# Products without a use on TensorE ahead of each tile's transposes in three combinations, and eight more ahead of two attentions' first tile

## The chip, the cores and the metric

One core of one Trainium2 chip runs the whole program. The metric is device time in microseconds (us), the median of several executions. Lower is better. All arithmetic is float32.

## The reference: what is computed

The reference is a vision tower on 1024 tokens (16 images of 64 patches) with 192 features. Four layers follow each other, each a token mixer and a feed-forward part with a layer norm ahead of it:

```
h = tokens(x)
h = h + attn0(norm(h));  h = h + moe0(norm(h))     # 16 experts, 3 picks
h = h + attn1(norm(h));  h = h + moe1(norm(h))     # 12 heads of 16; 16 experts, top 2
h = h + attn2(norm(h));  h = h + moe2(norm(h))     # 5x5 neighbourhood, 4 heads; 32 experts, top 2
h = h + mixer(norm(h));  h = h + kan(norm(h))
```

For this case three places matter: the end of each mixture of experts, where a token's expert outputs are weighted by its gates and added to `h`, which is then normalised and transposed for the next mixer; the two attentions `attn1` and `attn2`, a softmax over 192 keys per head and group; and what TensorE does first after each combination. The added products enter no output.

## The kernel before, in words

The stages run one after another. Each is a block in which every engine has its own hand-written list of instructions, with semaphores between them; a block ends when all engines are through with their lists, so work that ends last in a block moves the next block. Tokens are kept as eight tiles of 128 (`NT` = 8). TensorE is PE below.

**The combination** (`combine_stage`, L1096, run for `m0`, `m1` and `m2` with norms n2, n4 and n6). SP loads the gathered expert outputs, a tile each. In `m0` and `m1` PE first turns the gates (L1120) and multiplies them by the expert biases (L1128), one product of 16 rows by 192 columns for each tile, and DVE adds these to `h` (L1164). Then DVE walks over the tiles: for each it adds the picks (L1170), takes the statistics (L168, L188, L190), and three tiles later normalises (L203), for which POOL has meanwhile made the inverse root (L218). In `m2` a second root (L224) and a scaling (L212) follow. PE waits for each normalised tile and turns it in two transposes (L239, called from `norm.pe`), and ACT copies them out of PSUM (L272, or L276 and L278 in `m2`). PE may be two tiles ahead of ACT, since the transposes use banks 2 and 3 in turn. DVE and POOL never wait for PE after the bias products; ACT does.

**What follows each combination.** After `m0`: the query products of `attn1` (L522, L524), twelve products of 512 columns. After `m1`: the first layer of `attn2` (L678, L679), four of them, then a chain of smaller layers. After `m2`: the mixer's first products (L1753), four, and then a long row of others.

**The attentions** (`windowed_attention`, L383, called for `a1` and `a2`). PE's list is: scores of tiles 0 and 1; then for each t: scores of tile t+2, the products without a use (`idle_products`, L425 to L427: two of 256 columns of the identity by constants into bank 7, read by nobody), six transposes of tile t's probabilities (L414, which wait for ACT's exponentials, L486) and the product of tile t-1 (L585 in `a1`; L769, L771, L772 in `a2`). DVE scales the scores and takes maxima (L456, L459), POOL subtracts them (L474). The scores of a tile have to wait until DVE has read those of the tile before.

```
score(0)
score(1)
for t in range(NT + 1):
    if t + 2 < NT:
        score(t + 2)
    idle_products()
    if t < NT:
        turn(t)
    if t:
        product(t - 1)
```

A float32 product is two records in the trace; a transpose is one.

Of the kernel before, what the change touches and what calls it, by code (L numbers as in the profile page):

```python
# [23 lines left out]
HALF = 512  # L24
# [35 lines left out]
def sems(nc, ctx, prefix, *names):  # L60

    handles = [ctx.enter_context(nc.semaphore(f"{prefix}_{n}")) for n in names]

    def clear():
        for handle in handles:
            nc.gpsimd.sem_clear(handle)

    if prefix not in ("m0", "m1", "m2"):
        ctx.callback(clear)
    return handles  # L70
# [312 lines left out]
def windowed_attention(nc, T, name, score_products, scale, bias, heads, width, context_products, ctxs):  # L383

    W, CHUNKS = 192, 6
    keys = 4 * W // heads
    with ExitStack() as ctx:  # L390
        sb = lambda n, s: ctx.enter_context(nc.sbuf_tensor(f"{name}_{n}", s, F32))
        logit = sb("logit", [P, 2, 4, W])
        shifted = sb("shifted", [P, 2, 4 * W])
        prob = sb("prob", [P, 2, CHUNKS, P])
        probT = sb("probT", [P, 2, CHUNKS, P])
        top = sb("top", [P, NT, heads])
        inv = sb("inv", [P, NT, heads])
        s_c, s_s, s_l, s_m, s_sh, s_e, s_t, s_pT, s_o, s_a = sems(
            nc, ctx, name, "chain", "scores", "logits", "maxima", "shifted", "exps", "transposed", "probT",
            "products", "contexts")  # L400
        with nc.Block() as block:
            @block.tensor
            def _(pe):
                def score(t):
                    if t:
                        pe.wait_ge(s_l, t)
                    score_products(pe, t).then_inc(s_s, 1)

                def turn(t):
                    pe.wait_ge(s_e, t + 1)  # L410
                    if t:
                        pe.wait_ge(s_pT, 2 * t)
                    for b in range(CHUNKS):
                        mm = pe.transpose(T.ps[:, 4 + b // 3, (b % 3) * P:(b % 3 + 1) * P], prob[:, t % 2, b, :],  # L414
                                          T.ident)
                        if b % 3 == 2:
                            mm.then_inc(s_t, 1)

                def product(t):
                    if t:  # L420
                        pe.wait_ge(s_a, t)
                    pe.wait_ge(s_pT, 2 * (t + 1))
                    context_products(pe, t, 6, probT[:, t % 2, :, :]).then_inc(s_o, 1)

                def idle_products():  # L425
                    for n in range(2):
                        pe.matmul(T.ps[:, 7, 0:2 * P], T.ident, T.consts[:, 0:2 * P], start=True, stop=True)  # L427

                score(0)
                score(1)  # L430
                for t in range(NT + 1):
                    if t + 2 < NT:
                        score(t + 2)
                    idle_products()
                    if t < NT:
                        turn(t)
                    if t:
                        product(t - 1)

            @block.vector  # L440
            def _(dve):
                chain = Chain(dve, s_c)

                def context(t):
                    dve.wait_ge(s_o, t + 1)
                    o = T.ps[:, 6, 0:heads * (width + 1)].rearrange("p (h d) -> p h d", h=heads)
                    chain(dve.reciprocal(inv[:, t, :], o[:, :, width]))
                    dve.tensor_tensor(ctxs[:, t, :].rearrange("p (h d) -> p h d", h=heads), o[:, :, 0:width],
                                      inv[:, t, :].unsqueeze(2).to_broadcast([P, heads, width]),
                                      ALU.mult).then_inc(s_a, 1)  # L450

                for t in range(NT):
                    dve.wait_ge(s_s, t + 1)
                    if t >= 2:
                        dve.wait_ge(s_sh, t - 1)
                    dve.scalar_tensor_tensor(logit[:, t % 2, :, :], T.ps[:, 0:4, 0:W], scale, bias(t),  # L456
                                             ALU.mult, ALU.add).then_inc(s_l, 1)
                    dve.wait_ge(s_l, t + 1)
                    dve.tensor_reduce(top[:, t, :],  # L459
                                      logit[:, t % 2, :, :].rearrange("p g k -> p (g k)")  # L460
                                      .rearrange("p (h k) -> p h k", h=heads), AX_X, ALU.max).then_inc(s_m, 1)
                    if t >= 3:
                        context(t - 3)
                for t in range(NT - 3, NT):
                    context(t)
                dve.wait_ge(s_a, NT)

            @block.gpsimd
            def _(pool):
                for t in range(NT):  # L470
                    pool.wait_ge(s_m, t + 1)
                    if t >= 2:
                        pool.wait_ge(s_e, t - 1)
                    pool.tensor_tensor(shifted[:, t % 2, :].rearrange("p (h k) -> p h k", h=heads),  # L474
                                       logit[:, t % 2, :, :].rearrange("p g k -> p (g k)")
                                       .rearrange("p (h k) -> p h k", h=heads),
                                       top[:, t, :].unsqueeze(2).to_broadcast([P, heads, keys]),
                                       ALU.subtract).then_inc(s_sh, 1)

            @block.scalar  # L480
            def _(act):
                def exps(t):
                    act.wait_ge(s_sh, t + 1)
                    if t >= 2:
                        act.wait_ge(s_t, 2 * (t - 1))
                    act.activation(prob[:, t % 2, :, :].rearrange("p b k -> p (b k)"), shifted[:, t % 2, :],  # L486
                                   ACT.Exp).then_inc(s_e, 1)

                exps(0)
                for t in range(NT):  # L490
                    if t + 1 < NT:
                        exps(t + 1)
                    if t >= 2:
                        act.wait_ge(s_o, t - 1)
                    for q in range(2):
                        act.wait_ge(s_t, 2 * t + q + 1)
                        act.activation(probT[:, t % 2, 3 * q:3 * q + 3, :].rearrange("p b k -> p (b k)"),
                                       T.ps[:, 4 + q, 0:3 * P], ACT.Copy).then_inc(s_pT, 1)
# [597 lines left out]
def combine_stage(nc, T, m, norm_name, plus_x, bias=None, rms_weight=None):  # L1096

    E = m.E
    with ExitStack() as ctx:
# [7 lines left out]
        with nc.Block() as block:  # L1107
            @block.sync
            def _(sp):
                rows = T.rows_y[U * P:U * P + m.stride * N_TOK, :].rearrange("(t p k) d -> p t k d", p=P, k=m.stride)  # L1110
                for t in range(NT):
                    sp.dma_start(y[:, t, :, :], rows[:, t, 0:m.C, :]).then_inc(m.s_gathered[t], 16)
                    if t == 0 and bias is not None:
                        sp.dma_start(b[:, :], bias).then_inc(s_b, 16)

            @block.tensor
            def _(pe):
                if bias is not None:
                    for t in range(NT):
                        mm = pe.transpose(T.ps[0:E, t // 4, (t % 4) * P:(t % 4 + 1) * P], m.gates[:, t, :], T.ident)  # L1120
                        if t % 4 == 3:
                            mm.then_inc(s_tp, 1)
                    pe.wait_ge(s_b, 16)
                    for t in range(NT):
                        pe.wait_ge(s_gT, t // 4 + 1)
                        if t >= 4:
                            pe.wait_ge(s_h, t - 3)
                        pe.matmul(T.ps[:, 4 + t % 4, 0:D], gatesT[:, t * P:(t + 1) * P], b[:, :],  # L1128
                                  start=True, stop=True).then_inc(s_bm, 1)
                for t in range(NT):  # L1130
                    norm.pe(pe, t)
                norm.pe_end(pe)

# [1437 lines left out]
```

## Time and profile before

| | us |
|---|---|
| median of 3 executions | 1497.73 |
| lowest and highest | 1493.59, 1498.34 |
| profiled execution, its own time | 1497.64 |
| span of its trace, first to last instruction | 1495.7 |
| PE busy | 1228.0 (82%) |
| DVE busy | 674.3 (45%) |
| ACT busy | 448.3 (30%) |
| mean granted TensorE clock | 0.865 |

The 1.9 us between the profiled execution's time and its span lie outside the trace. Busy shares are means over stages with different limits: in the combinations DVE is busy and PE mostly waits; in the attentions PE is busy nearly all the time. The granted clock is given as a share of 2.4 GHz, and 0.50 stands for 1.2 GHz.

### The profile page before, as it was taken

Reading aid. Unit: us, or ns where it says so; the run is one execution under the profiler, and the core shown is the slowest. Engines: PE = TensorE matmul, PEld = TensorE weight load, DVE = VectorE, ACT = ScalarE, POOL = GpSimd, SP = SyncE. Lnnn points to the kernel's source line nnn. Section 1 sums busy time; section 2 is a strip of 40 time slices with the busy share of each in tenths; the row PEclk is TensorE's granted clock in tenths of the full one; section 3 lists DMA queues with packets and bytes.
Section 4 is the critical chain, followed back from the end, with each engine's and each line's share of the span. In section 5 each row is a group of like instructions: output and inputs, shape, how many; then the busy total and the mean of one; then the engine's idle time right before and its main releaser. Section 6 shows DMA issues by size and latency. Waiting matters only on the chain. (4 is left out here: it accounts for less than half of the span.)

```text
span 1495.7 us, 23332 instructions
## 1 busy us (share of the span) xinstructions
PE 1228.0 (82%) x7464; PEld 955.8 (64%) x7464; DVE 674.3 (45%) x1808; ACT 448.3 (30%) x1059; POOL 266.3 (18%) x307
## 2 busy tenths in 40 slices
PE   6847996584499769628999998395887999999998
PEld 5625775274489727518999998053655444479998
DVE  3453663656011255441111111577334643669990
ACT  1313453141133224203233232134033413335530
POOL 1124453133222213140111111411201000000000
PEclk8867998686599958658999999597688999999999
DMA  7622885001589510064878773113002121212221
GB/s 240 202 85 91 243 267 177 1 3 45 175 264 289 182 51 1 1 218 141 270 247 273 268 248 148 43 29 56 3 1 85 57 85 60 74 64 85 70 79 43
DMA packets 85690, 185.51 MB, mean 124 GB/s; under 512 B 17383, under 2 KB 49355, under 8 KB 79342
## 3 DMA queue, kind: packets, MB, share of 16 engines
q1 hardware_dynamic: 78078, 168.42, 35.7%
q0 software_dynamic: 7104, 14.56, 2.8%
q10 hardware_dynamic: 432, 1.57, 0.3%
q8 instruction: 42, 0.69, 0.2%
q14 instruction: 34, 0.28, 0.1%
HBM read 159.29 MB, written 25.21 MB: 123 GB/s over the span
## 5 line engine op out<-in xcount | busy, mean ns | idle before, releaser
L2306 PE MATMUL ps<-kan_basis,kan_w 128*128 128x512 f32 x384 | 166.9, 598 | 8.9 <-DVE kan_basis L2286 8.9
L2314 PEld LDWEIGHTS ps<-kan_w,kan_basis 128*128 128x128 f32 x1024 | 166.4, 190 | 1.1 <-issue 1.1
L2314 PE MATMUL ps<-kan_w,kan_basis 128*128 128x192 f32 x1024 | 166.8, 326 | 0.3 <-DVE kan_basis L2286 0.3
L2286 DVE SCALAR_TENSOR_TENSOR kan_basis<-kan_knot,kan_spline 128x1024 f32<-128x1024 f32 (+1 forms) x112 | 106.9, 989 | 76.3 <-PE ps L2306 72.0
L2306 PEld LDWEIGHTS ps<-kan_basis,kan_w 128*128 128x128 f32 x384 | 73.7, 192 | 101.7 <-issue 101.7
L1435 PE MATMUL ps<-m_h,m2e_w 128*128 128x128 f32 x1152 | 132.4, 276 | 4.3 <-issue 3.8
L1435 PEld LDWEIGHTS ps<-m_h,m2e_w 128*128 128x128 f32 x1152 | 130.5, 192 | 6.7 <-issue 5.9
L1274 DVE COPY m2e_xsT<-ps 128x128 f32<-128x128 f32 x36 | 10.2, 283 | 173.8 <-PE ps L1263 173.8
L1465 ACT ACTIVATE m_h<-ps,m2e_w 128x128 f32<-128x128 f32 x144 | 41.2, 369 | 135.3 <-PE ps L1435 135.3
L1291 POOL DMA_INDIRECT rows_y_out<-m2e_y,m2e_y_at x36 | 34.6, 960 | 234.0 <-DVE m2e_y L1286 228.5
L218 POOL TENSOR_TENSOR n_rstd<-n_var,power 128x1 f32<-128x1 f32 x64 | 38.3, 600 | 209.1 <-DVE n_var L190 209.1
L1090 POOL DMA_INDIRECT slots_x_out<-xn,m_slots x56 | 61.1, 1091 | 79.4 <-DVE m_slots L1029 63.3
L2223 ACT ACTIVATE kan_near<-kan_dist 128x1024 f32<-128x1024 f32 (+1 forms) x28 | 24.5, 876 | 141.0 <-DVE kan_dist L2257 141.0
L1389 ACT ACTIVATE m_h<-ps,m1e_w 128x128 f32<-128x128 f32 x144 | 38.5, 400 | 74.5 <-PE ps L1340 74.5
L239 PE MATMUL ps<-consts,xn 128*96 128x128 f32 x96 | 28.3, 404 | 37.8 <-DVE xn L203 37.8
L1458 ACT ACTIVATE m_h<-ps,m2e_w 128x128 f32<-128x128 f32 x144 | 39.2, 383 | 38.0 <-PE ps L1340 38.0
L1381 PE MATMUL ps<-m1e_w,m_h 128*128 128x192 f32 x288 | 48.7, 326 | 0.0
L272 ACT ACTIVATE x<-ps 96x256 f32<-96x256 f32 x48 | 18.3, 380 | 101.2 <-PE ps L239 101.1
L1381 PEld LDWEIGHTS ps<-m1e_w,m_h 128*128 128x128 f32 x288 | 46.5, 190 | 0.1
L239 PEld LDWEIGHTS ps<-consts,xn 128*96 128x96 f32 x96 | 12.7, 181 | 49.9 <-DVE xn L203 46.9
L1335 PE MATMUL ps<-m1e_xsT,m1e_w 128*128 128x128 f32 x288 | 37.8, 293 | 7.3 <-issue 3.5
L1335 PEld LDWEIGHTS ps<-m1e_xsT,m1e_w 128*128 128x128 f32 x288 | 36.9, 208 | 8.2 <-issue 6.8
(498 smaller groups left out, 2308.7 us busy)
## 6 DMA issues: line engine op xcount, KB each, us to landing
m2e_w<-in_e_w SPq DMA_DIRECT2D x36, 1154.0 KB, 7.5
m1e_w<-in_e_w SPq DMA_DIRECT2D x24, 576.0 KB, 5.5
kan_w<-in_kan_w SPq DMA_DIRECT2D x12, 1024.0 KB, 4.9
kan_w<-in_kan_w SPq DMA_DIRECT2D x16, 768.0 KB, 4.2
m0e_w<-in_e_w SPq DMA_DIRECT2D x32, 336.0 KB, 4.1
m0e_w<-in_e_w SPq DMA_DIRECT2D x32, 291.0 KB, 3.8
m1e_w<-in_e_w SPq DMA_DIRECT2D x24, 387.0 KB, 4.6
m2e_w<-in_e_w SPq DMA_DIRECT2D x36, 258.0 KB, 2.7
```

The costliest lines, as they stand in the source:

```text
L218: pool.tensor_tensor(self.rstd[:, t:t + 1], self.var[:, t:t + 1], power, ALU.pow).then_inc(self.s_rstd, 1)
L239: mm = pe.transpose(T.ps[0:DC, bank, col + c * P:col + (c + 1) * P], src[:, t, c * DC:(c + 1) * DC], T.ident)
L1090: pool.indirect_dma_start(T.slots_x, bass.IndirectOffsetOnAxis(m.slots[:, k, t:t + 1], 0), T.xn[:, t, :], None).then_inc(m.s_scattered, 16)
L1335: pe.matmul(out(u, j), w1[:, u, j * P:(j + 1) * P], xsT[:, u, 0, :], start=starts_bank(j), stop=False)
L1381: mm = pe.matmul(out, h1[:, u, j * P:(j + 1) * P], w2[:, u, j * D:(j + 1) * D], start=(j == 0), stop=(j == FC - 1))
L1389: act.activation(h1[:, u, j * P:(j + 1) * P], layer1_out(u, j), ACT.Gelu, bias=w1[:, u, F + j:F + j + 1]).then_inc(s_g, 1)
L1435: mm = pe.matmul(out, w23[:, u, k * F + j * P:k * F + (j + 1) * P], h1[:, u, k * P:(k + 1) * P], start=(k == 0), stop=(k == FC - 1))
L1458: act.activation(h1[:, u, j * P:(j + 1) * P], layer1_out(u, j), ACT.Gelu, bias=w1[:, u, F + j:F + j + 1]).then_inc(s_g1, 1)
L1465: act.activation(h2[:, u, j * P:(j + 1) * P], T.ps[:, 4 * (u % 2) + 2, j * P:(j + 1) * P], ACT.Gelu, bias=w23[:, u, B2 + j:B2 + j + 1]).th ...
L2286: dve.scalar_tensor_tensor(basis[:, b % RING, 0:n], knot[:, u, 0:n], ROUND + k, spline[:, u, 0:n], ALU.is_equal, ALU.mult).then_inc(s_basi ...
L2306: mm = pe.matmul(T.ps[:, 4 * half + j, :], w[:, i % WRING, k * HID + j * P:k * HID + (j + 1) * P], basis[:, b % RING, 0:HALF], start=start ...
L2314: mm = pe.matmul(T.ps[:, 4 * half + t, 0:D], basis[:, b % RING, c * HALF + t * P:c * HALF + (t + 1) * P], w[:, i % WRING, (2 * k + c) * D: ...
```

## The change

`idle_products` takes a count: ten at t = 0, two for every other t, in both attentions. And in the combination PE does two products of 512 columns, identity by constants, into bank 0, ahead of each tile's wait and transposes. They write a part of bank 0 that nobody reads after them, and use constants that lie in SBUF from the start; nothing else waits for them.

```diff
-                def idle_products():
-                    for n in range(2):
+                def idle_products(count):
+                    for n in range(count):
                         pe.matmul(T.ps[:, 7, 0:2 * P], T.ident, T.consts[:, 0:2 * P], start=True, stop=True)
...
-                    idle_products()
+                    idle_products(2 if t else 10)
...
                 for t in range(NT):
+                    for n in range(2):
+                        pe.matmul(T.ps[:, 0, :], T.ident, T.consts[:, 0:HALF], start=True, stop=True)
                     norm.pe(pe, t)
                 norm.pe_end(pe)
```

PE's list in the combination after `m0`, before the change (L239 are the eight tiles' transposes, L1128 the bias products, L522 the next stage):

```order
L1128 MATMUL ps<-m0c_b,m0c_gatesT 128x192 x8
L239 MATMUL ps<-consts,xn 96x128 x16
L1107 UNCONDITIONAL_BRANCH
L515 UNCONDITIONAL_BRANCH
L522 MATMUL ps<-x,a_w 128x512
```

And with it, to the third tile:

```order
L1128 MATMUL ps<-m0c_b,m0c_gatesT 128x192 x8
L1132 MATMUL ps<-consts 128x512 x2
L239 MATMUL ps<-consts,xn 96x128 x2
L1132 MATMUL ps<-consts 128x512 x2
L239 MATMUL ps<-consts,xn 96x128 x2
L1132 MATMUL ps<-consts 128x512 x2
L239 MATMUL ps<-consts,xn 96x128 x2
```

The two new products stand between one tile's transposes and the next one's, seven times in each combination, and once ahead of the first.

PE's list in `attn1`, before the change (L578 scores, L414 the transposes of the first tile):

```order
L578 MATMUL ps<-a_qT 64x64 x72
L427 MATMUL ps<-consts 128x256 x2
L414 MATMUL ps<-consts,a_prob 128x128 x6
L578 MATMUL ps<-a_qT 64x64 x24
L427 MATMUL ps<-consts 128x256 x2
L414 MATMUL ps<-consts,a_prob 128x128 x6
```

And with it:

```order
L578 MATMUL ps<-a_qT 64x64 x72
L427 MATMUL ps<-consts 128x256 x10
L414 MATMUL ps<-consts,a_prob 128x128 x6
L578 MATMUL ps<-a_qT 64x64 x24
L427 MATMUL ps<-consts 128x256 x2
L414 MATMUL ps<-consts,a_prob 128x128 x6
```

Only the first group grows, from two products to ten. No other engine's list changes.

## Rows read from the trace of the kernel before

**Rows 1.** The page: engines' busy time, and the granted clock in 40 slices
```profile
PE 1228.0 (82%) x7464; PEld 955.8 (64%) x7464; DVE 674.3 (45%) x1808; ACT 448.3 (30%) x1059; POOL 266.3 (18%) x307
PEclk8867998686599958658999999597688999999999
```

**Rows 2.** Busy time by stretch; PEclk is the granted clock
```profile
core 0: us, PE busy (x) PEld busy (x) DVE busy (x) ACT busy (x) POOL busy (x), PEclk, DMA share, GB/s
256.60:262.20 5.60, 5.48 (x16) 4.98 (x16) 2.50 (x7) 0.00 (x0) 0.00 (x0) 0.50 0.85 296
282.50:287.90 5.40, 5.34 (x7) 2.27 (x8) 3.05 (x3) 0.60 (x1) 0.00 (x0) 0.50 0.00 2
305.00:315.10 10.10, 9.07 (x126) 7.25 (x128) 5.75 (x7) 4.29 (x8) 5.89 (x4) 0.50 0.01 2
543.80:550.40 6.60, 6.53 (x8) 2.07 (x8) 1.58 (x5) 0.59 (x1) 0.00 (x0) 0.50 0.48 179
567.70:578.00 10.30, 7.16 (x42) 4.93 (x42) 6.57 (x10) 3.68 (x8) 3.63 (x3) 0.50 0.01 2
616.00:628.00 12.00, 11.08 (x51) 10.12 (x50) 5.20 (x22) 2.66 (x7) 3.03 (x5) 0.50 0.00 0
965.00:970.80 5.80, 5.73 (x8) 0.96 (x8) 3.72 (x3) 0.59 (x1) 4.91 (x13) 0.52 0.01 3
```

**Rows 3.** PE in order of time, combination after m0: start, length, idle before
```profile
270.34 0.66 PE L239 MATMUL ps<-consts,xn 128*96 128x128 f32 x2 [8.18 <-DVE xn L203]
272.53 0.66 PE L239 MATMUL ps<-consts,xn 128*96 128x128 f32 x2 [1.52 <-DVE xn L203]
...
279.09 2.42 PE L239 MATMUL ps<-consts,xn 128*96 128x128 f32 x8 [1.53 <-DVE xn L203]
282.56 2.05 PE L522 MATMUL ps<-x,a_w 97*128 97x512 f32 x2 [1.05 <-PEq L1107]
```

**Rows 4.** The same, combination after m1
```profile
533.26 0.66 PE L239 MATMUL ps<-consts,xn 128*96 128x128 f32 x2 [6.36 <-DVE xn L203]
535.00 0.66 PE L239 MATMUL ps<-consts,xn 128*96 128x128 f32 x2 [1.07 <-DVE xn L203]
...
540.19 2.42 PE L239 MATMUL ps<-consts,xn 128*96 128x128 f32 x8 [1.07 <-DVE xn L203]
543.88 1.99 PE L678 MATMUL ps<-x,a_fc 97*96 97x512 f32 x2 [1.26 <-PEq L1107]
```

**Rows 5.** The same, combination after m2
```profile
954.15 0.66 PE L239 MATMUL ps<-consts,n_xr 128*96 128x128 f32 x2 [23.52 <-DVE n_xr L212]
...
963.30 0.63 PE L239 MATMUL ps<-consts,n_xr 128*96 128x128 f32 x2 [0.29 <-ACT x L278]
965.07 1.86 PE L1753 MATMUL ps<-x,a_in 96*12 96x512 f32 x2 [1.14 <-PEq L1107]
```

**Rows 6.** Wide products of 512 columns at the full clock, in order of time
```profile
288.70 1.02 PE L522 MATMUL ps<-x,a_w 97*128 97x512 f32 x2
289.56 1.02 PE L524 MATMUL ps<-x,a_w 96*128 96x512 f32 x2
```

**Rows 7.** PE in order of time, attention a1
```profile
307.02 2.08 PE L427 MATMUL ps<-consts 128*128 128x256 f32 x4
308.89 1.49 PE L414 MATMUL ps<-consts,a_prob 128*128 128x128 f32 x6
...
316.37 1.13 PE L427 MATMUL ps<-consts 128*128 128x256 f32 x4
317.34 0.82 PE L414 MATMUL ps<-consts,a_prob 128*128 128x128 f32 x6
...
320.58 0.82 PE L414 MATMUL ps<-consts,a_prob 128*128 128x128 f32 x6
```

**Rows 8.** PE in order of time, attention a2
```profile
575.14 2.08 PE L427 MATMUL ps<-consts 128*128 128x256 f32 x4
577.01 1.30 PE L414 MATMUL ps<-consts,a_prob 128*128 128x128 f32 x6
...
579.74 0.49 PE L414 MATMUL ps<-consts,a_prob 128*128 128x128 f32 x3
```

## The prediction

> **What bounds the kernel now.** I read the page first. PE is busy 1228.0 us of 1495.7, and the clock it is granted is below nine tenths in many slices [rows 1]. That mean says little about the touched places, so I then cut the span into stretches around them [rows 2] and listed PE's instructions there in order of time [rows 3 to 8].
>
> In the combinations PE waits for DVE. After m0 a tile is ready every 2.19 us (270.34, 272.53, and the fifth at 279.09), its two transposes take 0.66 us, and PE stands idle for 1.52 us before the next [rows 3]. After m1 the period is 1.73 us with 1.07 us idle [rows 4]. The last four tiles come almost at once: after m0 they are one row of eight transposes, 2.42 us long. PE's last transpose ends at 281.51 after m0, 542.61 after m1 and 963.93 after m2 [rows 3, 4, 5]; the next stage starts 1.05 to 1.3 us later. So whatever moves PE's last transpose moves the next stage by as much.
>
> The clock is at half, 1.2 GHz, at the start of each next stage: from 282.56 to about 287.9, from 543.88 to 550.4 and from 965.07 to 970.8, with PE busy 5.34, 6.53 and 5.73 us of it [rows 2]. Then it rises to 2.4 GHz. Those are wide products, so half of these 5.3, 6.5 and 5.7 us is what a full clock would give back. One warning stands in the first of these rows: during the bias products, 256.6 to 262.2, PE is busy 5.48 of 5.60 us, and the clock stays at half. Those use 16 of the array's 128 rows. Being busy is therefore not by itself enough. The added products use all 128 rows, like the two of L427 in a2, where the clock rose 2.8 us after they started (575.14, rise at 578.0) [rows 2, 8].
>
> **What a product costs.** Two records of L522 start 0.86 us ahead of the next two [rows 6]: one float32 product of 512 columns takes 0.86 us at the full clock, two take 1.72. Two of 256 columns, from 316.37 to the transposes at 317.34, take 0.97 us: 0.86 of columns and 0.11 of turning to the transposes [rows 7]. At half clock it is 1.87 us (307.02 to 308.89). Six transposes take 0.82 us at the full clock, so two take 0.27. A tile in a combination thus occupies PE for 1.72 + 0.11 + 0.27 = 2.10 us at full clock, 4.20 at half. That is no less than the periods of 2.19 and 1.73 us leave: there is no slack in which the pair could hide once anything has been lost, and none in the last four tiles, which are ready together.
>
> **Combinations, added.** The pair ahead of the first tile is free: PE is idle for 8.18, 6.36 and 23.52 us before that tile, and at half clock the pair needs 3.4. If that cover went, it would cost at most those 3.4 us. Seven pairs follow. The first tile's transposes end at 271.00, 533.92 and 954.81 [rows 3, 4, 5]. From there seven tiles at full clock need 7 x 2.10 = 14.7 us, and each us spent at half clock adds half a us. How long does it stay at half? The rows give 5.3, 6.5, 5.7 and 2.8 us from the start of wide work to the rise, mean 5.1; of these 0.66 are the first tile's transposes, so 4.4 us, which adds 2.2. The last transposes end at 271.00 + 16.9 = 287.9, at 550.8 and at 971.7: **6.4, 8.2 and 7.8 us later, 22.4 in all**. The bounds are no time at half (15.8 in all) and the longest rise, 6.5 us (24.6).
>
> DVE, POOL and the loads do not wait for these transposes. ACT's copies follow each at once, as now. The two banks in turn do not bind, since a copy takes less than a pair of products. Late next is the next stage's first product, by the full amount.
>
> **Combinations, given back.** PE reaches the next stage with the clock at full, only some 1.1 us of idling later. The three half-clock stretches then run at full and lose half: (5.3 + 6.5 + 5.7) / 2 = **8.8 us back**. Each is a chain through PE: the query products after m0; the first layer after m1, which all else in a2 waits for; the mixer's first four products, after which the PE work runs on without a gap. Bounds: nothing back, if the clock falls in the gap, and not more than 8.8.
>
> **Attentions.** Before a1's first transposes the pair runs from 307.02, at half clock [rows 7]. Ten products need 10 x 0.43 + 0.11 = 4.4 us at full; with a rise after 5.1 us, 2.55 more: they end at 314.0 rather than 308.9. What follows then runs at full. The second tile's transposes come 2.5 us later (2.7 in a2, part of it at half [rows 8]; 3.24 with a product between, 317.34 to 320.58 [rows 7]) and the third's 3.24 us after that, at 319.7. Now they start at 317.34: **+2.4 us**. In a2 the ten start at 575.14 and end at 582.1, the second tile's transposes start at 584.6 instead of 579.74: **+4.8 us**. Here the clock had risen already at 578.0, so less is won. Bounds for both together: a rise after 2.8 us instead of 5.1 takes 1.2 off each, 4.9 in all; one after 6.5 adds 0.7 to each, 8.6. The exponentials that these transposes wait for (DVE, POOL, ACT) are ready before the ten products end, and PE is the busy engine of this loop, so nothing absorbs the delay.
>
> **Sum.** +22.4 - 8.8 + 2.4 + 4.8 = +20.8 us on the profiled execution's 1497.64, thus 1518.4; that execution lies 0.09 us below the median of the runs shown, so I say **1518 us**.
>
> A rule that speaks against the change stands in the Trainium skill, TensorE: Matmul & The Clock Gate, Part 1: the penalty of the ramp is under 1% of a typical kernel's span. Taken at that, no more than 15 us could come back anywhere, and the sum would be at best 22.4 + 13.7 (sixteen more products of 0.86 at half clock) - 15 = +21 us. The three stretches above come to 8.8 us, 0.6%, and agree with it.
>
> **Rivals.**
> 1. *Hidden, and the clock held everywhere: not slower.* If the pair ahead of the first tile lifts the clock and it stays up, the combinations cost 15.8 us, of which 8.8 come back. In the attentions the half-clock stretches 305.0 to 315.1 and 567.7 to 578.0 go, and the ten products end early enough that a1 wins 0.6 and a2 0.9 us. That leaves +5.5. It is decided by a third stretch, a2's output part, 616.0 to 628.0, where PE is busy 11.08 us at half clock [rows 2]: if the clock held there it would give up to 5.5 us back, for 1497.6. From 1 us upward the result is not slower than the bound for no change. For it: PE is the busy engine there. Against it: nothing is added near it, and PE's idling before the first tile lets the clock fall.
> 2. *The clock never rises in the combinations,* as it did not in the bias products. Then seven tiles cost 29.4 us each time, 18.9 + 20.7 + 20.3 = 60 us later, nothing comes back, and the ten products cost 2 x 6.9 less what later rises return: about +70, 1568 us. For it: the first of rows 2. Against: 128 rows and 512 columns, and a2's rise.
> 3. *The gain is given back at the seam:* the clock rises in the combination and falls in the 1.1 us of idling. +29.6, 1527 us. A gap that short stands ahead of the wide stretches now, but never after a full clock, so the trace does not exclude it.
> 4. *The products do not run.* Nothing else changes then: 1497.7. The order of PE's list has them, so I give this no more than 1 in 100.
>
> **Chances.** Forecast's mechanism 0.77; seam 0.10; never rises 0.05; held everywhere 0.06; not run 0.01; the rest unknown. From one execution to the next the clock's rises come at other moments: two to three us over five such places. The forecast's own range is then 1509 to 1526. To leave out no more than 2 in 10 I take in the seam case and a little on the low side: **1508 to 1529 us**. A measurement of this kernel tells 0.3%, 4.5 us, from no change. Slower by more: 0.93. Within: 0.04. Faster: 0.03, from the first rival with luck.
>
> **What would show it.** L1132 as 48 products, 96 records, of about 0.43 us each at full clock, in rows with L239 and hardly any idle time between them; the last transposes at 17 us, not 11.2, after the first in m0; the granted clock at 1.00 when L522, L678 and L1753 start, their records half as long; the first L414 in a1 about 7 us after the first L427, the later ones 3.24 us apart as now. The prediction is wrong if the last transposes come less than 4 us later in each combination, if the clock is at 0.50 when the next stage starts, or if the rows of L1132 stay at half clock throughout.

## The result and the profile after

The changed kernel takes 1509.85 us (median of 6, 1506.29 to 1515.53), the one before 1497.99 us (6 runs). The ratio is 1.0101, 95% interval 1.0074 to 1.0127: slower by 11 to 19 us, and by 11.9 between the medians. The forecast was slower, 1518 us within 1508 to 1529. The profiled execution took 1507.46 us, with a span of 1505.5, 9.8 us more than the span before; the traces are compared on that.

PE in order of time, in the combination after m0 (start, length, what ran; the answer to rows 3):

```profile
262.09 3.78 PE L1132 MATMUL ps<-consts 128*128 128x512 f32 x4
270.33 0.66 PE L239 MATMUL ps<-consts,xn 128*96 128x128 f32 x2 [4.46 <-DVE xn L203]
270.79 3.20 PE L1132 MATMUL ps<-consts 128*128 128x512 f32 x4
273.83 0.38 PE L239 MATMUL ps<-consts,xn 128*96 128x128 f32 x2
274.05 1.88 PE L1132 MATMUL ps<-consts 128*128 128x512 f32 x4
275.77 0.38 PE L239 MATMUL ps<-consts,xn 128*96 128x128 f32 x2
...
285.45 0.38 PE L239 MATMUL ps<-consts,xn 128*96 128x128 f32 x2
286.88 1.10 PE L522 MATMUL ps<-x,a_w 97*128 97x512 f32 x2 [1.05 <-PEq L1107]
```

After the first tile PE never waits again: a pair, two transposes, a pair. A tile takes 1.94 us (273.83 to 275.77). The last transposes end at 285.83 instead of 281.51 [rows 3], 4.3 us later. The first pair stands in idle time, as thought. After m1 and m2 (rows 4 and 5):

```profile
534.45 0.66 PE L239 MATMUL ps<-consts,xn 128*96 128x128 f32 x2 [2.65 <-DVE xn L203]
...
550.62 0.38 PE L239 MATMUL ps<-consts,xn 128*96 128x128 f32 x2
552.26 1.07 PE L678 MATMUL ps<-x,a_fc 97*96 97x512 f32 x2 [1.26 <-PEq L1107]
...
962.36 0.66 PE L239 MATMUL ps<-consts,n_xr 128*96 128x128 f32 x2 [9.38 <-DVE n_xr L212]
...
977.91 0.38 PE L239 MATMUL ps<-consts,n_xr 128*96 128x128 f32 x2
979.43 3.59 PE L1755 MATMUL ps<-x,a_in 96*12 96x512 f32 x8 [1.14 <-PEq L1107]
```

From the first transposes to the end of the last it is 16.55 us after m1 (9.35 before) and 15.93 us after m2 (9.78 before): 7.2 and 6.2 us more. The next stages' products take 1.0 us where they took 1.9. The stretches cut like rows 2 (PEclk is the granted clock):

```profile
core 0: us, PE busy (x) PEld busy (x) DVE busy (x) ACT busy (x) POOL busy (x), PEclk, DMA share, GB/s
273.80:286.00 12.20, 12.04 (x39) 5.63 (x37) 6.11 (x23) 2.41 (x7) 2.41 (x4) 1.00 0.00 0
286.80:297.30 10.50, 10.42 (x24) 4.46 (x24) 4.44 (x5) 1.79 (x3) 0.00 (x0) 1.00 0.01 2
552.20:555.80 3.60, 3.54 (x8) 1.22 (x8) 1.58 (x5) 0.59 (x1) 0.00 (x0) 1.00 0.83 292
979.40:983.00 3.60, 3.57 (x9) 0.72 (x9) 2.71 (x2) 0.59 (x1) 2.75 (x8) 1.00 0.02 5
```

The clock is full in all three next stages. After m1 it also stays full further on, at the products of L692, where it had fallen once more before. The first of these two lines is of the kernel before, the second of the change:

```profile
557.58 1.91 PE L692 MATMUL ps<-aT,a_qkv 97*128 97x512 f32 x2
562.56 1.02 PE L692 MATMUL ps<-aT,a_qkv 97*128 97x512 f32 x2
```

The attentions (rows 7 and 8):

```profile
308.74 7.37 PE L427 MATMUL ps<-consts 128*128 128x256 f32 x20
315.94 0.82 PE L414 MATMUL ps<-consts,a_prob 128*128 128x128 f32 x6
...
321.62 0.82 PE L414 MATMUL ps<-consts,a_prob 128*128 128x128 f32 x6
...
578.97 7.08 PE L427 MATMUL ps<-consts 128*128 128x256 f32 x20
585.89 0.82 PE L414 MATMUL ps<-consts,a_prob 128*128 128x128 f32 x6
```

The first transposes start 7.20 and 6.92 us after the ten products do, 1.87 us before [rows 7, 8]; what follows runs at full.

Where the time went, by how much later than before each place is reached (first or last record of the line named, both traces):

| place | later by, us | step |
|---|---|---|
| a1's first products, L522 | 4.3 | +4.3 combination after m0 |
| a1's value products, L534 | 1.7 | -2.6 full clock at the seam |
| a1's output part, L601 | 4.3 | +2.6 ten products |
| second mixture, last tile's first transpose | 0.2 | -4.1, in the routing and the loop |
| a2's first products, L678 | 8.4 | +1.0, then +7.2 combination after m1 |
| a2's scores, L761 | 3.8 | -4.6 full clock at the seam |
| a2's last transposes, L414 | 8.4 | +4.6 ten products |
| m2's combination, first transposes | 8.2 | -0.2 |
| mixer's first products | 14.3 | +6.1 combination after m2 |
| mixer's next, L1760 (L1762 now) | 11.7 | -2.6 full clock at the seam |
| last product of the last stage | 9.9 | -1.8, in the mixer and after |

The combinations add 17.6, the seams (the starts of the stages behind them) give back 9.8, the attentions add 7.2: +15.0. Some 5 us are missing, most of them in a stage that the change does not touch. Steps in untouched stages have to be read with care: the trace of an unchanged copy of the kernel before (below) is 5.5 us late at the third mixture's routing and 0.7 us early at the last product. The experiments were made for the missing part, for the clock and for a better form.

### The profile page after: what moved, and what is told of

Same layout as the page of the kernel before. It is cut to its first block and busy times, and to the rows that moved or that the text cites. A ratio compares the mean times of both kernels' runs of the same rounds, so it can differ in the third digit from the quotient of the medians.

```text
span 1505.5 us, 23588 instructions
## 1 busy us (share of the span) xinstructions
PE 1266.7 (84%) x7592; PEld 977.4 (65%) x7592; DVE 674.5 (45%) x1808; ACT 447.0 (30%) x1059; POOL 265.9 (18%) x307
## 5 line engine op out<-in xcount | busy, mean ns | idle before, releaser
L1437 PE MATMUL ps<-m_h,m2e_w 128*128 128x128 f32 x1152 | 132.4, 276 | 5.3 <-issue 4.7
L1437 PEld LDWEIGHTS ps<-m_h,m2e_w 128*128 128x128 f32 x1152 | 130.5, 192 | 7.7 <-issue 6.7
L1132 PE MATMUL ps<-consts 128*128 128x512 f32 x96 | 56.0, 714 | 10.1 <-PEq L1300 10.1
L239 PE MATMUL ps<-consts,xn 128*96 128x128 f32 x96 | 25.1, 361 | 19.6 <-DVE xn L203 19.6
L1337 PE MATMUL ps<-m1e_xsT,m1e_w 128*128 128x128 f32 x288 | 37.4, 291 | 4.9 <-ACT m_h L1391 2.8
L1293 POOL DMA_INDIRECT rows_y_out<-m1e_y,m1e_y_at x24 | 23.0, 959 | 100.3 <-DVE m1e_y L1288 100.3
```

The lines of the kernel that those rows point to most:

```text
L1132: pe.matmul(T.ps[:, 0, :], T.ident, T.consts[:, 0:HALF], start=True, stop=True)
L1293: pool.indirect_dma_start(T.rows_y, bass.IndirectOffsetOnAxis(y_at[:, u:u + 1], 0), y[:, u, :], None).then_inc(s_out[u], 16)
L1437: mm = pe.matmul(out, w23[:, u, k * F + j * P:k * F + (j + 1) * P], h1[:, u, k * P:(k + 1) * P], start=(k == 0), stop=(k == FC - 1))
```

## The experiments

All were timed beside the kernel before on their own chip. Where none of the attentions' ten products is named, the count is two everywhere, as before.

**The two halves apart.** Only the attentions' ten products:

```diff
-                    for n in range(2):
-                        pe.matmul(T.ps[:, 0, :], T.ident, T.consts[:, 0:HALF], start=True, stop=True)
```

> Only the ten products ahead of the first tile in the two attentions, nothing in the combinations. If the delays seen in the trace of the change (a1's first transposes at 315.94 against 308.89 while the stage starts 1.70 us later, a2's last at 8.4 against 3.8 us later than before) go through to the end, this costs 2.6 + 4.6 = 7.2 us, some 1505. If what comes after (the second mixture of experts, whose loop ended only 0.2 us later in the trace of the change though it began 5 us later) takes a1's part up, 4 to 5 us.

1508.06 us (6 runs) against 1496.49: ratio 1.0086, 1.0059 to 1.0114, some 13 us. In its trace the ten products put a1's first transposes 5.0 us later, of which 2.2 are left at a1's output part; in a2 they add 4.8. Forecast were 2.4 and 4.8. But the timed runs are 5 us over the 7.2.

Only the combinations' pairs:

```diff
-                    idle_products(2 if t else 10)
+                    idle_products(2)
```

> Only the pairs in the three combinations; the attentions as before. Theory of two opposite terms: last transposes 4.3, 7.2 and 5.4 us later, 16.9 in all, given back at the seam by the full clock 2.6, 5.1 and 2.6, 10.3 in all: +6.6 us, 1504.6, between 1502 and 1508. Rival, that the give-back is luck of when the clock fell in one execution (m1's 5.1 holds 1.7 of it): +8 to +10. Rival, that the combinations carry the whole difference: +12.

1506.34 us: 1.0074, 1.0048 to 1.0100, some 11 us, near the upper expectation. Both halves by themselves cost more than the sum of their terms, and together (24) much more than the change (15).

**Does a delay go through?**

```diff
-                    idle_products()
+                    idle_products(16 if name == "a1" and t == NT else 2)
```

> Fourteen more products of 256 columns in a1 alone, behind all else but the last context product, at the full clock: 14 x 0.43 = 6.0 us on PE's path, no clock effect meant. If a delay goes through one to one, +6.0 us, 1504. If the second mixture of experts takes up what is late ahead of it (it took up 4 to 5 us in the trace of the change), +1 to +2.

1509.41 us: 1.0089, 1.0061 to 1.0118, some 13 us. It is not absorbed: the theory that the second mixture of experts swallows what comes late fell. But 6 us of products cost twice that (the interval starts at 9 us), so something other than delay had to be at work.

**Only the first four tiles.**

```diff
-                    for n in range(2):
+                    for n in range(2 if t < 4 else 0):
```

> Pairs ahead of the tiles 0 to 3 only, none ahead of 4 to 7; attentions as before. If the cost sits in the tail, where the last four tiles are ready together, and the gain in the clock at the seam, the last transposes end where they ended before (within 1 us) and the three next stages start at the full clock: -8.8 us from the half-clock stretches of before, 1489, between 1486 and 1492. Rival, that the clock needs the whole row of pairs to be up at the seam, or falls in the 1.1 us of idling: the same as before, 1497 to 1499.

1495.86 us (12 runs): 0.9997, 0.9977 to 1.0018, as the rival had it. PE in order of time after m1:

```profile
536.00 0.60 PE L239 MATMUL ps<-consts,xn 128*96 128x128 f32 x4
536.94 0.67 PE L239 MATMUL ps<-consts,xn 128*96 128x128 f32 x4 [0.34 <-ACT x L272]
537.90 0.39 PE L239 MATMUL ps<-consts,xn 128*96 128x128 f32 x2 [0.29 <-ACT x L272]
539.55 1.58 PE L678 MATMUL ps<-x,a_fc 97*96 97x512 f32 x2 [1.26 <-PEq L1107]
540.92 1.91 PE L679 MATMUL ps<-x,a_fc 96*96 96x512 f32 x2
```

The pairs have lifted the clock (transposes of 0.39 us), the last four tiles cost next to nothing, and then the clock is lost at the seam: 1.91 us for L679 where the change has 1.02. After m0 it was the same, after m2 it stayed up.

**A single product in the tail.**

```diff
-                    for n in range(2):
+                    for n in range(2 if t < 4 else 1):
```

> A pair ahead of the tiles 0 to 3 and a single product of 512 columns ahead of 4 to 7; attentions as before. Theory that the first four only lift the clock and that in the tail PE must stay dense to keep it over the seam: last transposes 1 us later than before (three times 0.86 + 0.22 us behind the fifth tile, which is ready at 279.1), next stages at the full clock in all three places, -8.8 there: some -5 us, 1491. Rival, that the clock falls at the seam as with no products in the tail (it did in two of three places): +1 to +3.

1496.94 us (12 runs): 1.0011, 0.9990 to 1.0033. The clock did hold at all three seams. After m0:

```profile
279.46 0.38 PE L239 MATMUL ps<-consts,xn 128*96 128x128 f32 x2
279.68 1.02 PE L1132 MATMUL ps<-consts 128*128 128x512 f32 x2
280.54 0.38 PE L239 MATMUL ps<-consts,xn 128*96 128x128 f32 x2
...
281.62 0.38 PE L239 MATMUL ps<-consts,xn 128*96 128x128 f32 x2
283.05 1.10 PE L522 MATMUL ps<-x,a_w 97*128 97x512 f32 x2 [1.05 <-PEq L1107]
```

A tile takes 1.08 us here (279.46 to 280.54). The seams gave back 2.7, 3.3 and 2.7 us, the tails cost 1.0, 2.5 and 2.8: a gain of 2.4 us in the trace at the touched places, none in the timed runs. The rest had to be elsewhere again.

**The same columns through 16 rows.**

```diff
-                        pe.matmul(T.ps[:, 0, :], T.ident, T.consts[:, 0:HALF], start=True, stop=True)
+                        pe.matmul(T.ps[:, 0, :], T.ident[0:16, :], T.consts[0:16, 0:HALF], start=True, stop=True)
```

> The pairs in the combinations as in the change, with the same 512 columns and so the same length, but through 16 of the array's 128 rows; attentions as before. Theory that the clock answers to the rows in use and not to the time busy (the bias products kept PE busy for 5.5 us at half clock): the clock never rises in the combinations, a tile takes 3.9 us, the last transposes end some 27.3 us after the first tile's, 17, 19 and 18 us later than before, nothing comes back at the seam: +54 us, 1551. Rival, that being busy is enough: as the pairs of 128 rows, +7 to +11, 1506.

1563.56 us (4 runs) against 1497.10: 1.0452, 1.0419 to 1.0486, +68 us. PE in order of time after m0, and the stretch as a whole:

```profile
269.35 0.66 PE L239 MATMUL ps<-consts,xn 128*96 128x128 f32 x2 [4.77 <-DVE xn L203]
269.94 3.77 PE L1132 MATMUL ps<-consts 16*128 16x512 f32 x4
...
299.44 0.66 PE L239 MATMUL ps<-consts,xn 128*96 128x128 f32 x2
301.15 2.05 PE L522 MATMUL ps<-x,a_w 97*128 97x512 f32 x2 [1.05 <-PEq L1107]
```

```profile
256.60:300.00 43.40, 38.63 (x63) 15.38 (x61) 19.43 (x64) 2.65 (x7) 4.95 (x8) 0.50 0.09 34
```

PE is busy 38.6 of 43.4 us, 30 us of it without a gap, and the clock stays at 1.2 GHz. With 128 rows and the same columns it was full 3.5 us after the first tile's transposes began. This is the second rival of the prediction made real. That rival said about 70 us, but with some 10 us of it from the attentions' ten products, which are not in this kernel. Its part for the combinations was 60, against the 68 measured.

**A pair where it is surely hidden, and nothing at all.** The pair ahead of tile 0 only:

```diff
-                    for n in range(2):
+                    for n in range(0 if t else 2):
```

> The pair ahead of tile 0 only, where PE idles for 6 to 24 us; attentions as before. It should cost nothing: within 2 us of before, 1497. Rival, that more code on PE costs some 4 us by itself (the second and third mixture's loops run 4 us longer in the traces of four kernels with added products than in the trace of before): +3 to +5.

1505.52 us (12 runs): 1.0062, 1.0041 to 1.0083, some 9 us, for six products that lie in 6 to 24 us of idle time. Not even the rival had expected so much.

> The kernel before, unchanged, as one more kernel: its ratio to before shows what the comparison gives for no change, and its trace shows how much a stage's length differs from one execution to another. Expected: within 0.2%, with the loop over the third mixture's experts between 228 and 234 us. If the loops of the kernels with added products are really longer, this one has 228 again.

1497.01 us (12 runs): 0.9998, 0.9975 to 1.0021. Where nothing is changed no difference shows, so the 9 us are real.

**Where a hidden product costs.** PE's waits in total (engine, tile and line, what ended the wait: us, times, longest) show a part of it, in the loops over the experts. Before, the change, and the control with 24 hidden products (below):

```profile
PE ps L1435 <- issue: 3.8, 6, 0.8
PE ps L1335 <- issue: 3.5, 1, 3.5
```

```profile
PE ps L1437 <- issue: 4.7, 6, 1.7
```

```profile
PE ps L1437 <- issue: 7.8, 6, 4.9
PE ps L1337 <- issue: 4.9, 1, 4.9
```

L1335 (L1337 with two lines more) is the second mixture's first layer, L1435 (L1437) the third's second layer. "Issue" is a wait for nothing that the profile shows. The kernel before stands still once for 3.5 us in the second mixture's loop and at most 0.8 in the third's. Across all kernels the longest such wait follows the number of PE instructions added ahead of the loop, a product being four (two loads and two multiplications):

| kernel | added ahead of m1's loop | its stall, us | ahead of m2's loop | its stall, us |
|---|---|---|---|---|
| before; its copy | 0 | 3.5; 4.4 | 0 | 0.8; 0.9 |
| pair at tile 0 | 8 | 2.8 | 16 | 4.6 |
| 14 products in a1 | 56 | none | 56 | 4.4 |
| ten in attentions | 32 | none | 64 | 4.5 |
| first four tiles | 32 | none | 64 | 4.3 |
| pair and single | 48 | none | 96 | 5.0 |
| pairs in combinations; through 16 rows | 64 | none | 128 | 4.5; 4.4 |
| the change | 96 | none | 192 | 1.7 |

That accounts for most of the 4.1 us missing in the second mixture: the change lost the second loop's stall of 3.5 us and got little of the third's. The other 1.8 us are missing in the mixer and after. There the unchanged copy moved by 3.7 us against before, so nothing can be read from them. The theory was then tested with products that touch nothing of the change: 16 columns each, in the routing, where PE idles 11 to 15 us.

```diff
+                for n in range(24 if m.name == "m2" else 0):
+                    pe.matmul(T.ps[0:16, 7, 0:16], T.ident[:, 0:16], T.consts[:, 0:16], start=True, stop=True)
                 pe.wait_ge(s_rt, 1)
```

> The kernel before, with 24 products of 16 columns (96 instructions of PE, weight loads counted) in the third mixture's routing, where PE idles 15.4 us; nothing in the combinations or attentions. Theory of code placement: PE's instructions come in pieces of 16 KB, and a piece that is fetched while a loop over experts runs stalls it once; such a stall of 4.5 to 5 us stands in the third mixture's loop in every kernel with 16 to 128 more instructions ahead of it, and none with 0. So this one costs 4 to 5 us, 1501.5, with a third group of tiles of 33 us instead of 28, though its products are hidden. Rival: hidden products cost nothing, 1497, and the stall belongs to what was changed in the combinations.

1503.67 us (12 runs) against 1493.65: 1.0056, 1.0035 to 1.0078, some 8 us. PE in order of time in the third loop:

```profile
752.98 9.47 PE L1437 MATMUL ps<-m_h,m2e_w 128*128 128x128 f32 x64 [4.93 <-issue]
```

The same place in the kernel before:

```profile
740.14 7.41 PE L1435 MATMUL ps<-m_h,m2e_w 128*128 128x128 f32 x64 [0.84 <-issue]
```

The stall is there, with nothing changed in the combinations. (The second loop, with nothing added ahead of it, stalls for 4.9 us here, for 3.5 and 4.4 in before and its copy.) And the stall costs more than its own length. The 64 records behind it take 9.47 us instead of 7.41, because the clock has fallen meanwhile (0.50 and then 1.00 are the granted clock):

```profile
753.00:757.20 4.20, 4.20 (x20) 4.20 (x21) 0.00 (x0) 0.00 (x0) 0.00 (x0) 0.50 0.98 382
757.30:762.30 5.00, 5.00 (x47) 5.00 (x47) 0.00 (x0) 1.14 (x4) 0.00 (x0) 1.00 0.49 162
```

So this stall costs 4.1 us more waiting than before and 2.1 us at half clock, 6.2 of the 8. In all eight kernels with a stall of 4.3 to 5.0 us the 64 records take 8.8 to 9.5 us. In the six with at most 1.7 us, before and its copy among them, they take 7.41. From the first to the last tile the third loop takes 232.1 to 234.6 us in the eight, and 227.1 to 228.3 in the six.

The trace also shows what arrives during the stall. The DMA queues in its 4.93 us (packets, MB, share of 16 engines):

```profile
q8 instruction: 1, 0.02, 1.1%
```

One packet of 16 KB of instructions runs from 749.59 to 750.47, and PE goes on 2.5 us after its end. In the other seven kernels with this stall, and in the change with its 1.7 us, PE goes on 2.4 to 2.5 us after the end of such a packet too. In the change the packet ends 0.7 us before the wait begins, so less of the wait is left. In the five kernels that wait for 0.8 to 0.9 us the last packet has ended 3.2 us or more before PE goes on. (The times of single packets are from the DMA records of the traces.)

The kernel with a pair and a single, and 40 such products:

```diff
+                for n in range(40 if m.name == "m2" else 0):
+                    pe.matmul(T.ps[0:16, 7, 0:16], T.ident[:, 0:16], T.consts[:, 0:16], start=True, stop=True)
                 pe.wait_ge(s_rt, 1)
```

> A pair ahead of tiles 0 to 3 and one product ahead of 4 to 7 in the combinations, and 40 hidden products of 16 columns in the third mixture's routing, which bring the added instructions ahead of that loop to 96 + 160 = 256, 16 KB. Theory of code placement: the third mixture's loop is then as in the kernel before (third group 28 us), the second one stays without its stall as in the same kernel without the 40 (17.4 us groups): 4.5 us less than that kernel, 1492, -0.3% against before. Rival, that more code only costs: 1497 or more.

1491.19 us (12 runs) against 1493.65: 0.9984, 0.9959 to 1.0009. With 256 added the third loop's longest wait is 0.9 us, the second has none. Against before the gain of 2.5 us is not clear of noise. So no timed run shows that lifting the clock at the seams pays, although the trace does.

Nothing but hidden products in the kernel before:

```diff
+                for n in range({"m1": 24, "m2": 40}.get(m.name, 0)):
+                    pe.matmul(T.ps[0:16, 7, 0:16], T.ident[:, 0:16], T.consts[:, 0:16], start=True, stop=True)
                 pe.wait_ge(s_rt, 1)
```

> The kernel before with nothing but hidden products of 16 columns: 24 in the second mixture's routing (96 instructions of PE, as many as stand ahead of the third mixture in the kernel with a pair and a single) and 40 in the third's (256 in all). Placement theory: the second mixture's loop loses its stall of 3 to 5 us, the third's stays without: -3 to -4 us against before, 1491. If so, most of what the best kernel so far gained (-6.1 us in its trace) is placement and not the clock at the seams. Rival: 0, the gain was the clock's.

1490.76 us (12 runs) against 1495.20: 0.9970, 0.9951 to 0.9989. Faster than before by 4.4 us, with more work; the second loop's stall is gone. The trace's gain at its last product is 7.4 us, more than the 6.1 of the kernel with a pair and a single: what that one had gained can all be placement, as the expectation said. Its only "issue" wait of PE in the two loops, in place of the two rows of before:

```profile
PE ps L1437 <- issue: 4.0, 6, 0.9
```

And the combinations' pairs with 32 of them:

```diff
+                for n in range({"m2": 32}.get(m.name, 0)):
+                    pe.matmul(T.ps[0:16, 7, 0:16], T.ident[:, 0:16], T.consts[:, 0:16], start=True, stop=True)
                 pe.wait_ge(s_rt, 1)
```

> The pairs ahead of all eight tiles in the three combinations, attentions as before, and 32 hidden products of 16 columns in the third mixture's routing (128 + 128 = 256 instructions). Placement theory: 4.5 us less than the same kernel without the 32, with no stall in either loop; against before the combinations' own +6.6 us less the second mixture's stall of 3 to 5: +2 to +3.5 us. Rival, that the combinations cost what the timed runs of that kernel showed, placement aside: +9 to +11.

1503.04 us (12 runs): 1.0041, 1.0018 to 1.0064, some 6 us. That is between the two expectations: less than without the 32 (11 us), more than the 2 to 3.5 forecast. The clean comparison for the pairs is this kernel against the one with hidden products alone, neither of which stalls: 1.0041 / 0.9970, +0.7%, some 11 us by the timed runs. The terms in the trace of the change give 7.8 (17.6 less 9.8). The two intervals together leave room for 6 to 15 us.

## Why the prediction was right or wrong

**Slower, and by PE's own time in the tails: right.** The pairs after the first tile leave PE no idle time; the last four tiles, ready together, could hide nothing. But +20.8 us was forecast and +11.9 measured. That the time lies in the forecast's range, at its lower edge, is in part luck: the misses below, one of them a step not thought of at all, all brought the time down.

**The cost of a tile: mis-sized.** Forecast 2.10 us at full clock; it measured 1.94. The term for two transposes (0.27) and the turn (0.11) was too large: between two pairs they take 0.22 together, since 1.72 of the 1.94 are columns. Over 21 tiles that is 3.4 us. The rest is the time at half clock after the first tile: the three stretches of seven tiles took 14.84, 15.89 and 15.27 us, where seven times 1.94 is 13.58. Twice the difference is 2.5, 4.6 and 3.4 us at half clock, and not 4.4 each time. So the combinations cost 17.6, not 22.4.

**The seams: the step held, its size by two errors.** 8.8 forecast, 9.8 measured. The gap of 1.05 to 1.3 us did not lower a clock that came from dense work, at any of the three seams. But 1.7 of the 9.8 us are a knock-on that was missed: before, the clock fell once more in a2 (L692 above, 1.91 us a pair of records), and in the change it did not (1.02). The stretches named in the prediction gave back some 8.1. What the three seams gave back, 9.8 us, is 0.65% of the span. The rule of the Trainium skill that the prediction quoted (TensorE: Matmul & The Clock Gate, Part 1: the ramp's penalty is under 1% of a typical kernel's span) agrees with that. For the kernel as a whole this shows nothing: its mean granted clock of 0.865 stands for some 404 us at half clock (an estimate, twice 0.135 of 1495.7), far more than these seams.

**The attentions: right, in size too.** +2.4 and +4.8 forecast, +2.6 and +4.6 measured; the ten products and the rise took 7.2 and 6.9 us against 7.0.

**The sum: a step was left out.** With the measured terms it is +15.0; the trace shows +9.9 at the last product. "Nothing else changes" was the hidden assumption. Added instructions move all code behind them, and a stall in the second mixture's loop, 3.5 us in the trace of before, vanished. It stood in that trace, as one wait of PE for "issue" in L1335. The medians' 11.9 us lie between the two sums; the ratio's 15, with its interval of 11 to 19, is the larger one.

**The rivals.** The clock never rising was excluded for 128 rows and shown for 16. The clock held everywhere did not happen: a2's output part stays at half clock as before (0.50 from 615 to 636 us). The gain lost at the seam happened only with a light tail.

**Open.** The stall and the half clock behind it account for the timed runs of two kernels within their intervals: 24 hidden products (6.2 of 8 us) and the pairs in the combinations (7.8, plus 5.8 in the third loop, less 3.5 in the second, against 11). In three kernels the timed runs are 4 to 6 us over the same sum: the pair at tile 0, the 14 products in a1 and, just within its interval, the ten products in the attentions. For the pair at tile 0 more time at half clock can be a part of it: the mean granted clock of its 12 timed runs is 0.8625, against 0.8655 for before, by the estimate above some 11 us more at half clock in 1500. Why, and where the rest lies, is open. That the stall is a wait for instructions is not proven, but the wait depends on the count of instructions ahead, the profile names no other cause, and in the third loop its end keeps a distance of 2.4 to 2.5 us to the end of an instruction packet.

## What to carry to other kernels

A useless product that lifts the clock pays for half of the half-clock stretch behind it at most (here 2.6 to 3.3 us a seam), so it must lie in idle time, with just enough of it at the end to keep PE dense; two wide products a tile in a tail of four tiles cost more than that. Differences of 0.3 to 0.6% in a kernel with big loops can be code placement alone: before crediting or blaming a change, run a control that only adds hidden instructions, and look at PE's waits for "issue" in loops and at the granted clock behind them. The lowest ratio to before, 0.9970, belongs to the kernel before with 64 hidden products of 16 columns.

## What was not expected of the hardware

- PE busy for 30 us without a gap through 16 rows never lifted the clock from 1.2 GHz; the same columns through 128 rows lifted it 3.5 us after the first tile's transposes began.
- The third loop over experts stood still once for 4.3 to 5.0 us with 16 to 128 more PE instructions ahead of it, 1.7 us with 192, and 0.8 to 0.9 with 0 or 256. Behind the long stalls the clock was at half, which cost another 1.4 to 2.1 us. The packets of the queue for instructions went from 42 to 43 or 44.
- Six hidden products of 512 columns cost 9 us, and 64 hidden ones of 16 columns won 4.4.
- In all three combinations the first transposes ran at half clock (0.66 us) although a pair had run ahead of them: 4.46, 2.65 and 9.38 us of waiting came between.
